# Constant matrix products in TensorE's two idle stretches around an expert stage

### What does this kernel compute?

```python
x = x + _L0_conv_ref(_ln_c(x), ...)          # 1x1 and 5x5 convolutions, linear attention, projection
t = _to_tokens(x)
t = t + _L0_ffn_ref(_ln_t(t), ...)
return _from_tokens(t, x)

def _L0_ffn_ref(x, W_g, w1, b1, w2, b2):
    probs = softmax(einsum('bsh,he->bse', x, W_g))
    top_w, top_idx = top_k(probs, 2)
    h = gelu(einsum('bsh,ehf->bsef', x, w1) + b1, approximate=False)
    expert_out = einsum('bsef,efh->bseh', h, w2) + b2
    sel = take_along_axis(expert_out, top_idx[..., None], axis=2)
    return einsum('bskh,bsk->bsh', sel, top_w)
```

### What was edited?

Each of the 32 dispatch DMAs now also counts up a semaphore when it is issued. TensorE multiplies constants (the 128x128 block of ones by 512 columns of half-precision constants) into a bank of PSUM whose content nobody reads afterwards: 40 such products after 20 issues, 26 more after 29 issues, both behind the register reads and ahead of the first tile's transpose, and 36 behind the last expert product.

```diff
-        s_sc, s_tab, s_sel = sem("rows_scattered"), sem("tables_ready"), sem("biases_split")
+        s_issued, s_sc, s_tab, s_sel = sem("scatters_issued"), sem("rows_scattered"), sem("tables_ready"), sem("biases_split")
...
                     pool.indirect_dma_start(rows_d, bass.IndirectOffsetOnAxis(ap=posu[:, r * NT + t:r * NT + t + 1], axis=0),
-                                            rr[r][:, t, :], None).then_inc(s_sc, 16)
+                                            rr[r][:, t, :], None, engine_sem=s_issued).then_inc(s_sc, 16)
...
             pe.wait_ge(s_wl, WPIECES)
             load_experts(0, TILES // 2)
             load_experts(TILES // 2, TILES)
+
+            def idle_products(n):
+
+                for _ in range(n):
+                    mm_(ps[5], onesh, csh[:, 0:F], start=True, stop=True)
+
+            pe.wait_ge(s_pos, CH)
+            pe.wait_ge(s_issued, 20)
+            idle_products(40)
+            pe.wait_ge(s_issued, 29)
+            idle_products(26)
             for t in range(XB):
                 x_transpose(t, t, 1, first=True)
...
             over_tiles(pe, step)
+            idle_products(36)
 
             for c in range(PC):
                 pe.wait_ge(s_ysum[c % 2], c // 2 + 1)
```

### What does the profiler show before the change?

How to read it: one execution, slowest core, us unless ns; L and a number is a source line. 1 busy time by engine, 2 the same in 40 slices (tenths; PEclk the granted TensorE clock), 3 DMA queues, 4 the chain that set the end, 5 groups by cost and what they waited for, 6 DMA issues and landing times.

```text
span 263.8 us, 5723 instructions
## 1 busy us (share of the span) xinstructions
PE 191.4 (73%) x1860; PEld 166.8 (63%) x1860; DVE 166.5 (63%) x540; ACT 128.2 (49%) x254; POOL 163.7 (62%) x198
## 2 busy tenths in 40 slices
PE   0389999999989896988741000698899999996051
PEld 0335979998989796755430000588799889995020
DVE  3879775371375744979879910177878878888042
ACT  2464084315303652739886000586688777873000
POOL 3069999599999642304777775137656656666250
PEclk9999999999999999798985555599999999999655
DMA  5900032260211225000111351545657676641392
GB/s 167 364 7 0 2 93 88 80 242 1 80 40 42 76 86 151 0 2 20 52 62 52 97 194 51 181 138 204 211 173 241 219 249 199 227 140 42 114 288 96
DMA packets 25532, 31.46 MB, mean 119 GB/s; under 512 B 3584, under 2 KB 16152, under 8 KB 25376
## 3 DMA queue, kind: packets, MB, share of 16 engines
q1 hardware_dynamic: 20832, 24.31, 28.1%
q0 software_dynamic: 2272, 4.69, 5.4%
q10 hardware_dynamic: 2400, 2.10, 2.7%
HBM read 14.13 MB, written 6.73 MB: 79 GB/s over the span
## 4 chain that ended last, share of the span: by engine, by line
POOL 26%; SPq 18%; PE 15%; DMA 13%; DVE 12%; issue 10%; ACT 3%; ACTq 1%; POOLq 0%
POOL ar_t L316 18%; PE ps L1053 7%; SPq L387 6%; SPq L362 6%; POOL expert_rows L454 5%; DMA ar_t<-expert_rows 5%; SPq L385 4%; DMA ar_qf<-rank_rows 3%; DMA bandf<-in_band 3%; PE ps L1006 2%; POOL w1p L429 2%; PE ps L1080 1%; DVE ar_ln L745 1%; DVE st L867 1%; DMA wst<-in_w 1%
## 5 line engine op out<-in xcount | busy, mean ns | idle before, releaser
L316 POOL TENSOR_TENSOR ar_t<-bandf,pwt 128x640 f32<-128x640 f32 (+1 forms) x56 | 60.4, 1114 | 12.4 <-DVE ar_ln L711 12.4
L465 POOL DMA_INDIRECT rank_rows<-ar_t x39 | 38.4, 985 | 30.0 <-DVE ar_t L979 28.9
L1053 PEld LDWEIGHTS ps<-ar_x,ar_t 128*128 128x128 f32 x480 | 54.4, 191 | 3.0 <-POOL ar_t L316 1.6
L1053 PE MATMUL ps<-ar_x,ar_t 128*128 128x128 f32 (+2 forms) x480 | 55.3, 274 | 1.2 <-POOL ar_t L316 1.2
L454 POOL DMA_INDIRECT expert_rows<-ar_t,rt x32 | 32.1, 1003 | 19.0 <-ACT ar_t L602 10.4
L1006 PE MATMUL ps<-ar_ln 128*128 128x128 f16 x468 | 40.2, 223 | 0.0
L959 DVE SCALAR_TENSOR_TENSOR ar_t<-ar_t 128x512 f16<-128x512 f32 x39 | 27.1, 695 | 14.6 <-ACT ar_t L490 12.2
L1006 PEld LDWEIGHTS ps<-ar_ln 128*128 128x128 f16 x468 | 35.2, 100 | 0.5
L1247 PE MATMUL ps<-w2p,ar_t 128*128 x156 | 34.2, 273 | 1.4 <-DVE ar_t L979 1.4
L1006 PE MATMUL ps<-csh,bs 128*128 x156 | 34.7, 223 | 0.0
L1216 PE MATMUL ps<-cst,ar_t 128*128 128x128 f32 x39 | 11.9, 305 | 28.9 <-DMA ar_t<-expert_rows 28.9
(11 more groups left out here) (142 smaller groups left out, 381.5 us busy)
## 6 DMA issues: line engine op xcount, KB each, us to landing
ar_ln<-w1p SPq DMA_DIRECT2D x39, 256.0 KB
wst<-in_w SPq DMA_DIRECT2D x16, 256.0 KB, 2.9
ar_t<-expert_rows SPq DMA_DIRECT2D x39, 65.0 KB
bandf<-in_band SPq DMA_DIRECT2D x3, 640.0 KB, 7.1
ar_ln<-in_x_tok SPq DMA_DIRECT2D x4, 256.0 KB, 4.3
ar_u<-in_x_ch ACTq DMA_DIRECT2D x1, 1024.0 KB, 4.7
ar_qf<-rank_rows SPq DMA_DIRECT2D x4, 256.0 KB, 5.6
ar_qf<-rank_rows ACTq DMA_DIRECT2D x4, 256.0 KB, 6.1
```

What stands on the lines that cost most here:

```text
L316: ins = engine.tensor_tensor(out[:, o, g0:g1], band, w.unsqueeze(2).unsqueeze(3).broadcast_to(shape), ALU.mult)
L465: pool.indirect_dma_start(back_d, bass.IndirectOffsetOnAxis(ap=meta[u][:, 1:2].bitcast(U32), axis=0), yy[u], None).then_inc(s_ysc[u], 16)
L1053: ins = mm_(out[:, :, y0:y1], th[h % 2][:, at:at + P], xpv[ty][:, :, g, y0 + dy:y1 + dy], start=dy == 2, stop=dy == 1)
```

### How long did it take before?

| what | value |
|---|---|
| median of three runs | 266.82 us |
| profiled execution, its own time | 265.96 us |
| its span | 263.8 us |
| TensorE matmul busy | 191.4 us (73%) |
| VectorE, ScalarE, GpSimd busy | 166.5, 128.2, 163.7 us |
| granted TensorE clock, mean | 0.889 |
| granted clock, 144 to 163 us | 0.50, no matmul recorded |
| granted clock, 163 to 170 us | 0.50 |
| granted clock, 175 to 245 us | 1.00 |
| granted clock, 245 to 250 us | 0.60, no matmul recorded |
| granted clock, 250 to 264 us | 0.50 |

### Did it help?

The kernel now needs 3.3% more time.

The kernel with the change takes 275.27 us (median, 274.15 to 276.37), the kernel before 266.56 us beside it: 8.7 us more, a ratio of 1.033 with a 95% interval of 1.028 to 1.037. The forecast was 267.1 us. The profiled execution after took 276.1 us with a span of 274.1 us, the one before 265.96 and 263.8 us, so the two traces differ by 10.3 us of span, a little more than the medians.

A forecast was written before the change was run, and what follows sets the result against it. Behind the first six tiles, SyncE's tile loads and table reads were taken to bound the chain, with TensorE waiting. The sum was 266.8 + 0.6 (unabsorbed lateness) - 0.3 (faster final transposes) = 267.1 us, range 265.4 to 269.8 us.

The forecast's parts named there:

- when the products start: Ahead of the first tile: products start near 156, behind split biases ending at 152.97 and some 3 us of table reading.
- the forecast's own sum without any absorption: Whole kernel: 266.8 us before, with the 4 us of first-tile lateness all staying, 271 us.
- The products' own length: Ahead of the first tile: 66 products, 9 slow at 0.455 us and 57 fast at 0.227, make 17.0 us.
- the late start would be absorbed: Expert stage: later waits for tile loads absorb most of the first tile's lateness, leaving 0.6 us.
- the warm gain: Opening of the expert stage: a warm start gives TensorE back about half of 4.2 us at half clock, 2.1 us.
- its strongest rival: Expert stage: late start not absorbed, delays loads six tiles on through their buffers; 4 us stay, 271 us; slower outcome 0.33.
- a warm start in time is worth next to nothing: Opening of the expert stage: the 2.1 us TensorE gains is hardly on the path, waited away at later tile loads.
- the 36 products fit into the idle stretch: Behind the last expert product: 36 products take 8.2 us in an idle stretch of 8.71 us.
- the full clock 0.3 us there: Kernel end: two of the last four transposes remain behind the last sum; full clock saves 0.3 us.

### Why was the prediction wrong?

**The main cause.** The 66 constant products ahead of the first tile ran from 162.27 to 178.53 us, while the first tile had landed by 168.27. The first tile transpose came at 178.37 instead of 166.83, 11.5 us late; for 10.1 of these the tile lay ready and the products held it up. From there to the end of the last expert product the stage took 76.3 us before and 74.8 us after, so only 1.5 us of the 11.5 came back in the profiled execution. The last expert product ended 10.1 us later (253.17 against 243.10), and behind it nothing changed by more than 0.3 us. In the medians the whole loss is 8.7 us, 275.27 against 266.56 us. Four kernels bear this out, each by its own count of products behind the table reads and ahead of the first tile:

| products ahead of the first tile | first transpose, us | stage to the last expert product, us | span, us | ratio to before |
|---|---|---|---|---|
| none (before) | 166.83 | 76.3 | 263.8 | |
| 12 | 167.28 | 76.1 | 264.1 | 1.002 (0.998 to 1.005) |
| 40 | 173.52 | 74.8 | 269.0 | 1.010 (1.005 to 1.016) |
| 66, and 36 at the end | 178.37 | 74.8 | 274.1 | 1.033 (1.028 to 1.037) |
| 66 | 180.35 | 74.7 | 276.1 | 1.039 (1.032 to 1.047) |

The stage is the difference between the first transpose and the end of the last product of the second expert weights. With the issue semaphore, its two waits and the 36 end products, but none in front, the kernel took 265.69 us, ratio 0.999 (0.995 to 1.003).

**The first failed step: when the products start.** The forecast saw that they stand behind the wait for the split biases and behind the reading of 39 table values, and not at the issue count. That was right: with 40 products and no semaphore at all they began at 162.25 us. But it put the reading at some 3 us, from one reading of six values by SyncE that took 1.87 us (scaled by the number of values, that row gives 12 us), and placed the start near 156. Both traces have the reading in full: two loads of 19 and 20 values, 2.29 and 6.10 us before, 2.28 and 6.11 us after, 8.4 us. The trace of before had held this row; it cost nothing there, as the engine waited for its tile longer still. With 5.4 us more of reading, the forecast's own sum without any absorption comes to about 276 us (an estimate: 266.8 plus 4 plus 5.4). Per value it is 8.4 / 39 = 0.215 us on average, 0.12 in the first read and 0.31 in the second. The Trainium skill, in Runtime: NRT & Kernel Launch, Instruction fetch mechanics, gives about 200 ns for each register even in bulk; the trace agrees on the average of both reads, not on each.

**The products' own length was right.** The forecast had 17.0 us, nine slow and 57 fast; it was 16.27 us, nine slow ones of 0.43 us and the rest at 0.216 us. That it was nine was in part luck, as how many are slow is not fixed. From the granted clock of the windows the half clock lasted 3.8 us after the first product with 12 products, 5.4 us with 40, and 5.9 us with 66 alone, where the 66 took 17.27 us. The Trainium skill, in TensorE: Matmul & The Clock Gate, Part 1, says that the count of slow matmuls differs from run to run of one kernel; these are single traces of different kernels, and they differ too.

**The second failed step: the late start would be absorbed.** The forecast left 0.6 us of a lateness of 6 us (4 after the warm gain), as TensorE stood waiting for tile loads later on and would skip those waits. With 40 products in front, no semaphore and none at the end, the lateness was about the one forecast, 6.7 us in the profiled execution; the last expert product ended 5.2 us late (248.27 against 243.10), and the median time was 269.02 us beside 265.55, ratio 1.010 (1.005 to 1.016; the profiled execution, with 271.05 us, was the longest of its kernel). The mistake was in the reading of one piece of the chain of waits, a DMA of 3.88 us. That is the time from issue to landing, and TensorE waited only for the last 1.2 us of it; before that it worked on other tiles. What TensorE waited is in another view, the waits of one engine (line, what it waited for, us in total, times, longest), here of the kernel before from 170 to 245 us:

```profile
PE ps L1216 <- DMA ar_t<-expert_rows: 3.1, 6, 1.2
PE ps L1247 <- DVE ar_t L979: 1.4, 2, 0.7
```

So all waits for loads in the stage from 170 us on come to 3.1 us, less than the lateness to be absorbed. And they did not go away: the same view of the kernel after, from 160 to 260 us, has

```profile
PE ps L1216 <- DMA ar_t<-expert_rows: 3.2, 4, 1.3
```

and with 40 products it is 3.1 us. The three waits of 175 to 190 us, 2.3 us together, were gone, but later tiles brought as much. SyncE reads its tables once in six tiles, and three of the four waits of the changed kernel, 2.9 us together, are for the 19th, the 31st and the 37th tile, each the first that is loaded after such a reading.

The forecast was right that in the kernel before SyncE's issues and table readings lie on the chain that ended last. But TensorE has little time to spare beside them. The chain of the kernel before has the seventh and the thirteenth tile load of SyncE:

```profile
173.41 0.34 SPq L385
...
184.66 0.34 SPq L385
```

So SyncE takes 11.3 us for six tiles, with a reading of its tables in between. In the changed kernel the chain, from the constant products on, is for the most part TensorE's until 205.5 us; here the products with the first weights of one tile after another, and the step to SyncE at the end:

```profile
183.82 0.89 PE ps L1006 x16
...
185.54 0.89 PE ps L1006 x16
...
187.26 0.89 PE ps L1006 x16
...
204.64 0.91 PE ps L1006 x16
205.69 0.98 SPq L387
```

A tile takes TensorE 1.72 us at full clock, six take 10.3 us. It could have made up at most its idle time, which was 4.8 us of the 76.3 us of the stage before, and it made up none of it: after the change it was idle for 5.4 us. What came back, 1.5 us, came with the clock: the granted clock over the stage was 0.97 before and 1.00 after, and TensorE's busy time fell from 71.5 to 69.4 us. The loads themselves moved with it in the changed kernel: the queue of SyncE, whose seventh tile load had waited for no TensorE instruction before, shows

```profile
SPq L385 <- PE ps L1216: 4.0, 1, 4.0
```

and issued that load at 178.82 instead of 173.41. The forecast had named this way, a late start that delays the loads six tiles on, as its strongest rival, at 271 us with 4 us of lateness.

**The step that held: a warm start in time is worth next to nothing.** With 12 products alone in front, ending as the first tile landed, the clock was full from 166.6 us on and the time was that of before, ratio 1.002 (0.998 to 1.005). TensorE's busy time in the stage fell from 71.5 to 70.1 us and its idle time rose from 4.8 to 6.0 us: it waited for ScalarE and VectorE at the first tiles, and then for loads that SyncE issued when it had before.

**The end.** The forecast said that the 36 products fit into the idle stretch, and they do: they end 1.15 us before the first sum is ready. It gave the full clock 0.3 us there, and none is measured: with the semaphore and the 36 products at the end but none in front, the ratio was 0.999 (0.995 to 1.003). In the changed kernel the last eight transposes, which are all on the chain that ended last, ran at half clock again: the granted clock was 0.50 from 265 us on, some 4 us after the last product, although transposes ran in between.

**What stays open.** With the 40 products moved ahead of the reads the first tile was on time, at 166.86 us, yet the time was 267.95 us against 266.87 us, ratio 1.005 (1.000 to 1.011). Behind the reads the same 40 had 1.010 (1.005 to 1.016). The intervals overlap, so how much of the loss of those 40 is their place behind the reads is not settled by the times, and whether the remainder of up to 1% is a clock that rises later is not shown (in its profiled execution TensorE was busy 1.0 us longer in the stage than before, and idle 0.9 us longer). Open too is why the first tile itself landed later: SyncE issued its first load at 166.27 to 167.15 us in the three executions with 40 or 66 products behind the reads, and at 164.80 to 165.11 us in the kernel before and the other three.

### What carries over to other kernels?

Before work is put into an engine's idle stretch, find out from the trace what else the engine does in it that isn't counted as busy: here 8.4 us of register reads, invisible in the busy share, filled the stretch and pushed the filler into the critical work. Filler that stands in program order ahead of critical work has to end before that work can start, with the slow clock counted in. And read what an engine could absorb from its own waits, not from transfer times in the chain: of 3.88 us of a DMA in flight TensorE waited 1.2, and 3.1 us for all loads of the stage.

### What did the runs show of the hardware?

- The reading of 39 table values into TensorE's registers took 8.4 us, on average 0.215 us for each value, in each of the traces but that of the kernel with the semaphore and the end products, where it took 8.2 us (2.28 and 5.87). The two reads were far from equal: 2.3 us for 19 values and 6.1 us for 20.
- The clock at the end fell to half while transposes ran: with full clock until 260.94 us of dense products, the transposes of 262 and 264 us were fast, and those from 266.13 us took the 1.27 us for four of the half clock.
